# A decoder layer on one core: the quantiser's factors from one root and made on VectorE, the first q and k by halves, and four jobs moved between VectorE and ScalarE

## The diff under test

The layer norm ahead of the feed-forward and the RMS norm behind it take their root from one number, `D*(1+1e-6)*var + D*1e-6*1e-5`, made on DVE; the rows go into the quantiser only centred, and the bound that the reference clips at becomes a `floor` beside the `top` (the largest magnitude). The level (larger of top and floor, times 1/127) and its reciprocal are made on DVE (`gain`) where POOL made them by multiply, power and multiply; POOL keeps the floors, the factors behind the products (`alpha1`, `alpha2`) and the columns for the bias. For the first batch, q and k are projected by feature halves, q and k of one half in one PSUM bank (`qk`), and each half is split and stacked apart; ScalarE issues only the three transfers of k's high part, SP the other nine of the first half. The copies of turned x move from ACT to DVE, and so do the sums of weight magnitudes; the negated rows of cross maxima move from DVE to ACT. `PLACES`, `LAST` and `FILLS` have new numbers; in `FILLS` the matmuls ahead of the last steps fall from 65 to 24.

```diff
--- before.py
+++ after.py
...
-    ('xt', None, 0): 8, ('k_w', None, 0): 6, ('q', None, 0): 1, ('k', None, 0): 2, ('v', -1, 0): 23,
-    ('head', -1, 0): 1, ('head', -1, 2): 4, ('head', -1, 4): 2, ('head', -1, 5): 3, ('max', -1, 0, 0): 4,
-    ('head', -1, 7): 5, ('spread', 16, 14): 5, ('den', 16, 15): 6, ('spread', 16, 15): 5, ('down', 16, 1, 1): 3,
-    ('turn1', 16, 3, 0): 8, ('up', 16, 3, 0): 6, ('turn1', 16, 3, 1): 3, ('turn2', 16, 2, 1): 8,
-    ('turn2', 16, 3, 0): 9, ('down', 16, 2, 1): 3, ('turn2', 16, 3, 1): 6, ('down', 16, 3, 0): 3,
+    ('xt', None, 0): 5, ('k_w', None, 0): 3, ('qk', None, 0, 0): 3, ('qk', None, 0, 1): 4, ('v', -1, 0): 6,
+    ('head', -1, 0): 5, ('head', -1, 2): 1, ('head', -1, 3): 3, ('head', -1, 4): 1, ('head', -1, 5): 1,
+    ('max', -1, 0, 0): 2, ('den', 16, 15): 3, ('spread', 16, 15): 2, ('down', 16, 1, 1): 1,
+    ('turn1', 16, 3, 0): 2, ('turn2', 16, 2, 0): 5, ('turn1', 16, 3, 1): 1, ('turn2', 16, 3, 0): 7,
+    ('down', 16, 2, 1): 1, ('turn2', 16, 3, 1): 1, ('down', 16, 3, 0): 1,
...
-    start = [("q_w", 0), ("xt", 0), ("k_w", 0), ("q", 0), ("k", 0)]
+    start = [("q_w", 0), ("xt", 0), ("k_w", 0), ("qk", 0, 0), ("qk", 0, 1)]
...
-        def restack(eng, b, name, c=None):
+        def split_count(b, c=0):
+            return c + 1 if b == 0 else b + 2
+        def restack(eng, b, name, c=None, of_parts=("hi", "mid", "lo")):
...
-                eng.wait_ge(s[f"{name}_{part}_ready"], b + 1)
+                if part not in of_parts:
+                    continue
+                eng.wait_ge(s[f"{name}_{part}_ready"], split_count(b, c or 0))
                 for g in rows:
                     eng.dma_start(st[g:MAXROW:SPREAD, b % 2, :, of], src[:, of]).then_inc(done, 16)
...
-                if name == "q" or name == "k" and b >= 1:
-                    restack(sp, b, name, 0 if b == 0 else None)
-                if name == "k" and b == 0:
+                if name in ("q", "k"):
+                    restack(sp, b, name)
+                if name == "qk" and step[2] == 0:
+                    restack(sp, b, "q", 0)
+                    restack(sp, b, "k", 0, ("mid", "lo"))
+                if name == "qk" and step[2] == 1:
+                    sp.wait_ge(s["k_first"], 96)
                     restack(sp, b, "q", 1)
                     restack(sp, b, "k", 1)
                     sp.wait_ge(s["own_ones_ready"], 1)
...
-            def quant_scale(b, c, peak, rms, w, g, a, g_ready, a_ready):
-
+            def floor1(b, c):
                 v = sc[:, b, :, c:c + 1]
-                link(pool.tensor_scalar(v[:, 4], v[:, peak], v[:, rms], EPS_Q, ALU.mult, ALU.max))
-                link(pool.tensor_tensor(v[:, 15], v[:, 4], minus_one[:, 0:1], ALU.pow))
-                pool.tensor_tensor(v[:, g], v[:, 15], v[:, rms + 1], ALU.mult).then_inc(g_ready, 1)
-                pool.tensor_scalar(v[:, a], v[:, 4], w_mean[:, w:w + 1], 1.0 / 127.0, ALU.mult,
-                                   ALU.mult).then_inc(a_ready, 1)
+                r = rstd[:, 2, b, c:c + 1]
+                pool.wait_ge(s["rstd_ready"], l_seq[(2, b, c)])
+                pool.tensor_scalar(v[:, 3], var_e[:, 2, b, c:c + 1], r, EPS_Q, ALU.mult,
+                                   ALU.mult).then_inc(s["floor1_ready"], 1)
...
-                link(pool.tensor_tensor(v[:, 3], v[:, 15], w_inv[:], ALU.mult))
-                link(pool.tensor_copy(alpha_inv[:, c, 0:2], v[:, 3].to_broadcast([P, 2])))
-                pool.tensor_tensor(alpha_inv[:, c, 2:3], v[:, 3], alpha_inv[:, c, 0:1].bitcast(F32),
+                pool.wait_ge(s["floor1_ready"], C * b + c + 1)
+                pool.wait_ge(s["gain1_ready"], C * b + c + 1)
+                link(pool.tensor_scalar(v[:, 0], v[:, 6], v[:, 3], w_inv[:], ALU.mult, ALU.mult))
+                link(pool.tensor_copy(alpha_inv[:, c, 0:2], v[:, 0].to_broadcast([P, 2])))
+                pool.tensor_tensor(alpha_inv[:, c, 2:3], v[:, 0], alpha_inv[:, c, 0:1].bitcast(F32),
                                    ALU.subtract).then_inc(s["alpha_inv_ready"], 1)
-            def norm3(b, c):
+            def alpha1(b, c):
                 v = sc[:, b, :, c:c + 1]
-                r = rstd[:, 2, b, c:c + 1]
-                pool.wait_ge(s["rstd_ready"], l_seq[(2, b, c)])
-                link(pool.tensor_scalar(v[:, 3], mv[:, 2, b, c, 1:2], r, r, ALU.mult, ALU.mult))
-                link(pool.tensor_scalar(v[:, 0], v[:, 3], EPS_RMS, float(D), ALU.add, ALU.mult))
-                link(pool.tensor_tensor(v[:, 1], v[:, 0], root[:, 0:1], ALU.pow))
-                link(pool.tensor_scalar(v[:, 2], v[:, 1], 127.0, None, ALU.mult))
                 if (b, c) == (0, 0):
                     wait_gen_done(pool, ("w2_t", 0), 2)
                     pool.wait_ge(s["bias_in"], 16)
                     link(pool.tensor_scalar(w_mean[:, 0:1], w_mean[:, 0:1], TINY, None, ALU.max))
                     link(pool.tensor_tensor(w_inv[:], w_mean[:, 0:1], minus_one[:, 0:1], ALU.pow))
-                    link(pool.tensor_scalar(w_inv[:], w_inv[:], 127.0, None, ALU.mult))
-                pool.wait_ge(s["peak1_ready"], C * b + c + 1)
-                quant_scale(b, c, 5, 1, 0, 6, 9, s["scale1_out"], s["alpha1_ready"])
+                    link(pool.tensor_scalar(w_inv[:], w_inv[:], 1.0 / EPS_Q, None, ALU.mult))
+                pool.wait_ge(s["level1_ready"], C * b + c + 1)
+                pool.tensor_scalar(v[:, 9], v[:, 4], rstd[:, 2, b, c:c + 1], w_mean[:, 0:1], ALU.mult,
+                                   ALU.mult).then_inc(s["alpha1_ready"], 1)
                 inverse_alpha(b, c)
                 signalled["alpha1_ready"] = C * b + c + 1
+            def floor2(b, c):
+                v = sc[:, b, :, c:c + 1]
+                pool.wait_ge(s["sq_done"], C * b + c + 1)
+                link(pool.tensor_scalar(v[:, 14], v[:, 10], EPS_RMS * INNER, None, ALU.add))
+                link(pool.tensor_tensor(v[:, 7], v[:, 14], root[:, 0:1], ALU.pow))
+                pool.tensor_scalar(v[:, 8], v[:, 14], v[:, 7], EPS_Q, ALU.mult, ALU.mult).then_inc(s["floor2_ready"], 1)
+            def alpha2(b, c):
+                v = sc[:, b, :, c:c + 1]
+                pool.wait_ge(s["level2_ready"], C * b + c + 1)
+                pool.tensor_scalar(v[:, 13], v[:, 15], v[:, 7], w_mean[:, 1:2], ALU.mult,
+                                   ALU.mult).then_inc(s["alpha2_ready"], 1)
+                signalled["alpha2_ready"] = C * b + c + 1
...
-                link(act.activation(w_sign[:, i * n:(i + 1) * n], w_raw[:, i * n:(i + 1) * n], ACT.Abs,
-                                    accum_out=w_abs[:, i, w:w + 1]))
...
-            def turned_rows(b):
-                k, tile = gen(("xt", b))
-                wait_gen_full(act, k)
-                act.activation(x_t[:], tile.rearrange("p (f t) -> p f t", f=2), ACT.Copy).then_inc(gen_free[k % 2], 1)
...
+            def first_high(c):
+                k, tile = gen(("qk", 0, c))
+                wait_gen_full(act, k)
+                act.activation(q_hi[:, c], tile[:, 0:256], ACT.Copy).then_inc(s["q_hi_ready"], 1)
+                act.activation(k_hi[:, c], tile[:, 256:512], ACT.Copy).then_inc(s["k_hi_ready"], 1)
...
-                act.activation(row(un, j), tile[0:8, 0:256].unsqueeze(1).to_broadcast([8, 4, S]), ACT.Copy,
-                               scale=-1.0).then_inc(gen_free[k % 2], 1)
+                if un.kind == "self":
+                    maxima = tile[0:8, 0:256].unsqueeze(1).to_broadcast([8, 4, S])
+                else:
+                    maxima = tile[0:1, :].rearrange("p (h t) -> p h t", h=2)
+                act.activation(row(un, j), maxima, ACT.Copy, scale=-1.0).then_inc(gen_free[k % 2], 1)
...
+                if l == 2:
+                    dve.tensor_scalar(var_e[:, l, b, cs], mv[:, l, b, cs, 1], D * (1.0 + EPS_RMS), D * EPS_RMS * EPS_LN,
+                                      ALU.mult, ALU.add).then_inc(s["var_ready"], 1)
+                else:
+                    dve.tensor_scalar(var_e[:, l, b, cs], mv[:, l, b, cs, 1], EPS_LN, None, ALU.add).then_inc(s["var_ready"], 1)
...
+            def magnitude(w, i):
+                if i == 0:
+                    dve.wait_ge(s[("w1_in", "w2_in")[w]], 16)
+                n = INNER * D // P // 4
+                dve.tensor_reduce(w_abs[:, i, w:w + 1], w_raw[:, i * n:(i + 1) * n], AX.X, ALU.add,
+                                  apply_absolute_value=True).then_inc(s["abs_done"], 1)
+            def turned_rows(b):
+                k, tile = gen(("xt", b))
+                wait_gen_full(dve, k)
+                if b >= 1:
+                    wait_gen_full(dve, gen_of[("v", b - 1, 0)])
+                dve.tensor_copy(x_t[:], tile.rearrange("p (f t) -> p f t", f=2)).then_inc(gen_free[k % 2], 1)
...
+            def first_low(c):
+                k, tile = gen(("qk", 0, c))
+                wait_gen_full(dve, k)
+                dve.wait_ge(s["q_hi_ready"], c + 1)
+                dve.wait_ge(s["k_hi_ready"], c + 1)
```

(127 more changed lines are left out.)

1 line of the change is left out of this document (removed), and 7 rows, old and new, of the table PLACES.

## The program it belongs to

```python
# x: (4, 256, 256); ctx: (4, 256, 256); 16 self heads of 16, 8 cross heads of 32; INNER = 1024
def simple_rms_norm(x, dim):
    rms = jnp.sqrt(jnp.mean(x * x, axis=-1, keepdims=True) + 1e-6)
    return x / rms * dim ** (-0.5)
def activation_quant(x):
    scale = 127.0 / jnp.clip(jnp.max(jnp.abs(x), axis=-1, keepdims=True), 1e-5)
    return jnp.clip(jnp.round(x * scale), -128, 127) / scale
def weight_quant(w):
    return jnp.sign(w) * jnp.mean(jnp.abs(w))
def bit_linear(x, w, b, dim_in):
    return jnp.einsum('bsd,od->bso', activation_quant(simple_rms_norm(x, dim_in)), weight_quant(w)) + b
def ffn(x):
    h = jax.nn.gelu(bit_linear(x, w1, b1, 256), approximate=False)
    return bit_linear(h, w2, b2, 1024)
x = x + causal_self_attention(layernorm(x), w_qkv, w_o)     # softmax of q k / 4 under a causal mask
x = x + cross_attention(layernorm(x), ctx, ctx)             # softmax of q k / sqrt(32), no projections
x = x + ffn(layernorm(x))
```

## The kernel as it stood

| | |
|---|---|
| time, median of 2 runs | 219.71 us (217.55 to 221.86) |
| the profiled execution: time, span | 217.96 us, 216.2 us |
| busy, PE / DVE / ACT / POOL | 190.8 / 146.7 / 151.0 / 116.1 us |
| mean granted TensorE clock | 0.992 of full speed |
| chain that ended last, by engine | PE 37%, DVE 23%, POOL 16%, ACT 11%, issue 7% |

### Its profile

One profiled execution on the slowest core, in us unless ns is written; L12 is line 12 of the kernel. 1 busy time (PEld: TensorE's weight loads), 2 busy tenths in 40 slices (PEclk: granted clock), 3 DMA queues, 4 the chain that ended last, 5 costly groups with the idle time before them and its releaser, 6 DMA issues.

```text
span 216.2 us, 4770 instructions
## 1 busy us (share of the span) xinstructions
PE 190.8 (88%) x1708; PEld 136.2 (63%) x1708; DVE 146.7 (68%) x328; ACT 151.0 (70%) x274; POOL 116.1 (54%) x271
## 2 busy tenths in 40 slices
PE   8985998899889999998998887879897988998985
PEld 5764776677668776786775654455555554555663
DVE  2393656464836798769699799777978885655631
ACT  6711886988998497978866154497969798544942
POOL 5522028246634585537312026844838688888881
PEclk9997999999999999999999999999999999999999
DMA  5974317812620558942467902400000000000002
GB/s 152 336 204 123 74 27 205 254 55 74 183 86 3 133 162 256 231 78 97 142 175 235 237 3 97 146 0 3 0 3 26 0 29 24 0 3 26 24 3 73
DMA packets 19895, 21.52 MB, mean 100 GB/s; under 512 B 2536, under 2 KB 15512, under 8 KB 19864
## 3 DMA queue, kind: packets, MB, share of 16 engines
q1 hardware_dynamic: 19008, 20.82, 34.3%
q10 hardware_dynamic: 864, 0.39, 0.7%
HBM read 8.52 MB, written 3.15 MB: 54 GB/s over the span
## 4 chain that ended last, share of the span: by engine, by line
PE 37%; DVE 23%; POOL 16%; ACT 11%; issue 7%; ACTq 2%; DMA 1%; POOLq 0%; DVEq 0%
PE ps_g L1068 14%; DVE mx L900 6%; PE ps_v L1185 5%; PE ps_g L1058 4%; PE ps_t L1136 4%; PE ps_s L1109 4%; POOL sc L540 3%; ACTq L392 2%; ACT probs L723 2%; PE ps_s L1115 2%; ACT own_st L729 2%; DVE stats L854 2%; DVE y L867 2%; DVE sc L984 2%; POOL sc L539 2%
## 5 line engine op out<-in xcount | busy, mean ns | idle before, releaser
L723 ACT ACTIVATE probs<-ps_t 128x384 f32<-128x384 f32 (+1 forms) x96 | 46.5, 533 | 6.1 <-PE ps_t L1136 5.4
L897 DVE TENSOR_REDUCE mx<-ps_s 128x3 f32<-128x384 f32 x64 | 33.3, 552 | 20.6 <-PE ps_s L1115 20.5
L525 POOL TENSOR_SCALAR_AFFINE_SELECT probs<-probs 128x512 f32<-128x512 f32 x32 | 20.8, 656 | 12.2 <-ACT probs L723 12.0
L1109 PE MATMUL ps_s<-own_st 96*128 96x256 bf16 (+1 forms) x128 | 21.1, 246 | 1.2 <-DVE mx L897 1.2
L532 POOL TENSOR_TENSOR rstd<-var_e,root 128x2 f32<-128x2 f32 (+1 forms) x16 | 10.1, 629 | 22.1 <-DVE var_e L862 22.1
L900 DVE TENSOR_REDUCE mx<-ps_s 128x2 fp32r<-128x512 f32 x32 | 21.0, 683 | 1.3 <-PE ps_s L1109 1.3
L1136 PE MATMUL ps_t<-own_st 104*128 104x256 bf16 (+1 forms) x128 | 21.1, 248 | 0.1
L729 ACT ACTIVATE own_st<-ps_g 8x1024 bf16<-8x1024 f32 x16 | 16.2, 1012 | 5.2 <-PE ps_g L1080 5.0
L1115 PE MATMUL ps_s<-mask,identb 128*128 128x256 bf16 x64 | 17.5, 273 | 0.0
L600 POOL CAST mx_part<-mx 128x8 bf16<-128x8 f32 x16 | 4.3, 269 | 23.4 <-DVE mx L905 23.1
L1068 PE MATMUL ps_g<-x_t,wqkv_t 128*128 128x256 f32 x64 | 15.0, 379 | 0.0
(11 more groups left out here) (149 smaller groups left out, 497.8 us busy)
## 6 DMA issues: line engine op xcount, KB each, us to landing
w_raw<-in_L_ffn_w SPq DMA_DIRECT2D x2, 1024.0 KB, 7.6
early_st<-scratch SPq DMA_DIRECT2D x6, 256.0 KB, 4.1
late_st<-scratch SPq DMA_DIRECT2D x6, 256.0 KB, 3.7
own_st<-k_hi SPq DMA_DIRECT2D x9, 128.0 KB, 2.4
own_st<-q_hi SPq DMA_DIRECT2D x9, 128.0 KB, 2.4
xs<-in_x SPq DMA_DIRECT2D x4, 256.0 KB, 5.7
ctx_raw<-in_ctx SPq DMA_DIRECT2D x8, 128.0 KB, 2.6
scratch<-y_hi SPq DMA_DIRECT2D x4, 256.0 KB, 2.3
```

The source lines that it names most:

```text
L525: pool.affine_select(out=p, in_=p, compare_op=ALU.is_ge, fill=0.0, base=0, pattern=[[0, 2], [0, C], [1, P]], channel_multiplier=-1).then_i ...
L723: act.activation(prob(un, i), src, ACT.Exp, scale=SCALE1 if un.kind == "self" else SCALE2).then_inc(s["exp_done"], 1)
L897: dve.tensor_reduce(mx[:, un.u % 2, i, :], tile[:, P:512].rearrange("p (n k) -> p n k", n=3), AX.X, ALU.max).then_inc(s["s_free"], 1)
L1109: last = pe.matmul(tile[:, m * 256 + few:(m + 1) * 256], q[0:MAXROW, m * P:(m + 1) * P], k[0:MAXROW, 0:256 - few], start=(m == 1), stop=(u ...
```

## Expected

It took DVE (110 to 138 us), PE, ACT and DVE together (138 to 168), then POOL as limits. Tail 6, cross 3, start 2 and self 1 sum to 12 us off 218 to 220: 207 us, range 201 to 213.

## Timing with the edit

The kernel now needs 4.3% less time.

The changed kernel takes 209.85 us (median; 208.1 to 220.0), the kernel before 218.92 us. The ratio is 0.9565 with a 95% interval of 0.9526 to 0.9603: 4.35% or about 9.5 us faster. Medians are here of all executions and ratios of the fast ones alone, without those whose granted clock was lower, so the two need not agree to the last tenth. The profiled execution of after took 211.32 us, with a span of 209.6 us; its clock stood at 0.66 from 10 to 15 us, so stages are compared by their lengths, not by their ends.

The account below looks back on a forecast made before the run.

Parts of the forecast that it names:

- four terms: Whole kernel: tail 6, cross stage 3, start 2 and self stage 1 us, together 12 us off 218 to 220.
- The end: 6 us forecast: Tail, 168 to 206 us: 10.8 us of POOL work leaves; 6 counted as won, since PE is also busy.
- the estimate of 0.4 us per factor: Tail: two 128x1 DVE operations per factor with their link, 3.6 us for nine factors on an engine with room.
- The cross stage: 3 us forecast: DVE loses sixteen 0.68 us rows, about 11 us, less some 3 for gains; 3 us counted for the stage.
- PE would be the next limit there: Cross stage, 110 to 138 us: DVE's relief can be won only until PE's 23.42 us binds.
- The forecast way to a slower kernel: 138 to 168 us: ACT becomes the wait, thinner filling lowers the clock; ends at 222 us; slower by over 2%: 0.04.
- The start: 2 us forward forecast: Start: halves and the shorter list of issues should bring the first heads 2 us forward.
- The premise: Start: ACT was held up issuing k's transfers until 18.0 us, ahead of the copy v's projection needs.
- The self stage: 1 us forecast: Self stage: ACT loses the magnitude passes and the turned copies, giving about 1 us.

## Review

### Why the direction and size were near, and why the reasons were not

The prediction was 207 us (201 to 213), faster by a sum of four terms read from the work that leaves full engines; 209.85 us was measured, against 218.92 before.

**The main cause.** The gain comes from three things that only work together: the quantiser's factors off POOL, the negated cross rows off DVE, and the steps of the cross stage and the end put at other places in the engines' lists (with thinner filling at the end). With start and self stage as before, the four corners are:

| | old places | new places |
|---|---|---|
| quantiser on POOL, rows on DVE | 218 to 219 us | 236.6 us |
| quantiser's factors on DVE, rows on ACT | 224.1 us | 210.8 us |

Moving the work alone makes the kernel 2.4% slower, the places alone make it 8.3% slower, both make it 3.4% faster. Of the two moves neither can be spared: in the changed kernel, the old quantiser gave 229.9 us and the rows back on DVE 217.3 us. The rows alone at the old places were not run. From 210.8 to 209.85 us is left for the first batch's halves, the turned copies and the magnitudes; the self stage is 2.0 us shorter with them, and the two intervals overlap.

**The step that failed: that time follows from busy time taken away.** The prediction gave each stage the share of the removed work that the next fullest engine would leave, and gave the new places and the order of the end no term of their own. With exactly that work removed and the places kept, the kernel took 224.1 us, where the terms for the cross stage and the end would give 210. The cross stage shows where the sum breaks (lengths between the same copies of sums, in the profiled executions):

| kernel | first three cross units: length, DVE busy, clock | the five behind: length, clock |
|---|---|---|
| before | 25.4 us, 22.5 us, 1.00 | 48.2 us, 1.00 |
| factors and rows moved, old places | 26.3 us, 16.4 us, 1.00 | 55.1 us, 0.81 |
| factors and rows moved, new places | 21.2 us, 18.1 us, 1.00 | 48.6 us, 1.00 |

In the first three units DVE, nearly full before, lost 6 us of work at the old places and no time was won; with the same work at the new places they are 5.0 us shorter, and the clock was whole in both. Each engine takes its list in order. At the old places DVE stood 11.0 us in four waits in front of the reciprocal of the cross sums, and work that was ready stood behind it. In the longest, 5.93 us, PE had the turn that the reciprocal needs behind two steps of the feed-forward (`turn1` and `up`). At the new places it was 1.5 us in one wait, and with the old work at the old places 2.5 us in two. The Trainium skill, TensorE: Matmul & The Clock Gate, in its table of specifications, calls the queues of ScalarE, VectorE and GpSimdE strict first-in first-out; by that rule DVE can't take ready work past a waiting operation, and the trace agrees: a centring whose means were ready at 133.75 us ran at 142.91, behind the reciprocal. Which of the moved places counts most was not run.

**What part the clock has.** With the work moved and the old places, PE did 0.31 us of work from 136 to 138 us, and from 140 to 146 us the granted clock was 0.50, 1.2 GHz instead of 2.4. Three of the five units behind ran at a mean of 0.71, 0.85 and 0.64 and took 38.2 us, against 31.7 at the new places with the clock at 1.00; the last two, at 1.00 in both, took 17.0 and 16.9. So of the 11.5 us by which the two cross stages differ, 5.0 came with the clock whole and 6.5 in units in which it had fallen. As an estimate from the rows, 30 x 0.24 + 22 x 0.13 = 10 us of full clock are missing (0.76 from 138 to 168 us, 0.87 from 168 to 190), so not all of it was on the path. That the waits of PE brought the clock down is read from this order of events; no run isolates it.

**The end: 6 us forecast, 3.7 found.** That POOL would leave the chain was right: its share fell from 16% to 2%. The two operations on DVE cost 209 and 164 ns, so the estimate of 0.4 us per factor was right too. Too large was the share counted as won: with the factors moved alone, at the old order and filling, the stretch behind the last cross unit shrank by 0.9 us (28.7 to 27.8). What comes next are PE, ACT and DVE in turn, and 1.3 us of the 3.7 are the filling that was thinned, as the stretch with the old filling shows (26.3 against 25.0 us); so moves and order are left with 2.4.

**The cross stage: 3 us forecast, 3.7 found.** The size is near, the price of a row was not. Eleven us of rows less 3 for factors, of which 3 would show: put back in the changed kernel they cost about 7 us, 6 of them in the cross stage. Five of the six lie in its first three units (26.3 us instead of 21.2), where DVE then had 24.0 us of work and the clock was 0.93. That PE would be the next limit there came true: in the changed kernel it had 19.9 us of work in the 21.2. The forecast way to a slower kernel was that ACT would become the wait and the thinner filling let the clock fall. ACT did come to 28.39 of 30 us from 138 to 168, with 585 ns for a row, but the stage was still 3.7 us shorter than before; and the clock stood at 1.00 from 110 to 206 us.

**The start: 2 us forward forecast, 1.4 to 2.8 us back found.** The premise was that ACT's list of transfers held back the copy of v's weights, at 18.05 us, and with it the first heads. In the profiled execution of after that copy came at 17.90. There the copy of turned x, which moved to DVE, stood behind the second batch's statistics, and these waited for that batch's load until 8.99 us. On DVE, PE and SP:

```profile
10.13 0.68 DVE L914 COPY x_t<-ps_g 128x512 f32<-128x512 f32 x1
...
10.96 3.65 PE L1131 MATMUL ps_g<-x_t,wqkv_t 128*128 128x256 f32 x8 [2.15 <-DVE x_t L914]
...
15.06 1.95 SPq L400 DMA_DIRECT2D own_st<-q_hi  x3
```

Before, the copy began on ACT at 7.50 us, eight matmuls behind it took 1.89 us, and the first high part of q left at 10.99.

The changed kernel with the old filling at the end has the same start, and in its profiled execution the statistics began at 7.10 us and the clock stood at 1.00 up to 30 us. On DVE, PE, SP and ACT:

```profile
8.25 0.69 DVE L908 COPY x_t<-ps_g 128x512 f32<-128x512 f32 x1
...
9.86 1.97 PE L1125 MATMUL ps_g<-x_t,wqkv_t 128*128 128x256 f32 x8 [1.05 <-ACT wqkv_t L696]
...
12.28 1.96 SPq L394 DMA_DIRECT2D own_st<-q_hi  x3
...
15.12 0.61 ACT L699 ACTIVATE wqkv_t<-ps_g 128x512 f32<-128x512 f32 x1
...
19.54 2.51 SPq L394 DMA_DIRECT2D own_st<-q_hi  x3
...
27.23 0.60 SPq L394 DMA_DIRECT2D own_st<-k_lo  x1
```

Here the premise held: v's weights were copied at 15.12 us, 2.9 us sooner, and PE began the first heads' scores at 19.66 us instead of 22.25. But the step from the first heads to the whole unit failed. A half holds q and k, so PE waits for k's weights too and begins at 9.86 us instead of 8.43; and the second half's transfers, which wait for all of the first, begin at 19.54 us instead of 14.91 and end with k's low part at 27.23 instead of 22.92. The first unit needs both halves, and its sums came at 51.2 us, 1.4 us later than before. With the copy put ahead of the statistics the first transfer left at 12.32 us and the first sums came at 51.0; the time of the whole, 209.75 us, did not change by anything that can be told from the changed kernel's.

**The self stage: 1 us forecast, 2.0 found**, with the magnitudes and turned copies on DVE; which part of the change gives it was not run apart.

So the total of 12 us forecast stands against 9.5 because two terms were too high and two too low, and the two largest hung on a condition that was not in the sum. That it came so near is partly luck: the direction was right because the change brought its own places with it, not by the step that the sum rests on. (The four terms found add up to 6.6 us, the difference of the two profiled spans, of which that of after had the late start.)

### What to carry to other kernels

In a kernel whose engines walk through written lists, a move of work from one engine to another is half a change: the other half is where the step then stands in every list. Judge the two together, and read from the waits which operation an engine stands in front of, not only how busy it is; ready work behind that operation is what a new place sets free. An engine that lost work has won nothing yet if it now only waits: here DVE went from 22.5 us of work in 25.4 to 16.4 in 26.3.

The Trainium skill, Perfetto Trace Analysis, under Optimizing GPSIMD Operations, advises to prefer implementations on other engines where possible. Operation by operation the trace agrees (597 ns for the reciprocal by power on POOL, 164 ns on DVE); for the kernel, that move alone made it slower (223.6 us), and it paid only with the rows off DVE and the steps placed anew.

### What the runs showed that was not expected

The same work in another order differs by 13.3 us of 218, and an order that suits one split of the work is 8.3% slower with the other split. The granted clock goes with it: the mean was 0.93 to 0.98 in the profiled executions where work and places did not fit (0.927 with the new places and the old work) and 0.99 where they did, and three units in which it fell took 38.2 us instead of 31.7. And 41 unread matmuls at the end, which in the kernel before had stood beside a chain that ran mostly through POOL, cost about 1.3 us, by one trace, once POOL was out of the way.
